# Eight-core two-layer attention and feed-forward kernel: fourteen more matmuls on zeros, and a new order of the jobs

## The chip, the cores and the metric

One Trainium2 chip, eight cores, each with two of the sixteen sequences. Every core runs the same program and they do not talk to one another. The metric is the device time of the slowest core, in microseconds, as the median of the runs.

## The reference

```python
x = x + attn_a(layernorm(x))      # 16 heads of 8, rotary q and k, softmax over all 512 keys
x = x + ffn(layernorm(x))         # layernorm again inside, 128 -> 512 -> 128, silu, int weights
x = x + attn_b(layernorm(x))
x = x + ffn(layernorm(x))         # x: (16, 512, 128) f32
...
scores  = einsum('bhqd,bhkd->bhqk', q, k) * HEAD_DIM ** -0.5
weights = softmax(scores, axis=-1)
attn    = einsum('bhqk,bhkd->bhqd', weights, v)
```

## The kernel before, in words

A core has four items (layer 0 of its two sequences, then layer 1 of them) of two halves each, u = 0 to 7. For a half the input is normalized (`ln_stat`, `ln_in`), transposed on TensorE (`x_t`, line 658), and multiplied with the weights of q and k (`qk`, line 790) and of v (`v`, line 801). q and k are rotated on VectorE or GpSimd and split into three bf16 parts of falling size, which SyncE writes to DRAM and reads back as stacks in which eight terms of a head lie on eight rows (`part_out`, `low_stack`, `high_stack`). For the first item two of the eight pairs of heads skip this trip: TensorE places their parts by matmuls with a table (`pick`, line 745), VectorE copies the q side (line 981) and ScalarE the k side (line 918).

The scores are computed twice. First for the maximum: job `max` m is two matmuls of 128x512 (`score_max`, line 687) and two reductions on VectorE of 128x512 (line 978). Four such jobs make a group; of the groups' maxima GpSimd makes bf16 parts (`split_max`, lines 1175 to 1182), TensorE transposes them (`max_t`, line 761), ScalarE copies them (line 876), and a small DMA (`rows_in`, line 495, on SyncE's queue or ScalarE's) puts them into the q stack as one more term. Then `exp` e computes the scores again with the maximum taken off (`score_exp`, line 704), ScalarE takes the exponential (line 864), and `pv` e sums with v (line 723). After sixteen of these a half goes through `o_copy`, `o_t`, `attn_t`, `out`, the second normalization (`post_stat`, `ln_post`), `h_t`, `fc1` (line 839), `silu` and `fc2` (line 848).

What sets the order of the work is the table `PLACES` (line 75): for each kind of job a list of places. `schedule()` (line 164) sorts all jobs by their place into `JOBS`, and each engine's block walks through `JOBS` and issues its share of every job. The places are used for nothing but this order, and each engine works its own list in order. The tables of PSUM banks (`vec_banks`, three banks read by VectorE; `act_banks`, four read by ScalarE) follow from the order as well.

The job `warm_up` (line 730) stands twice in the table, at places -64.15 and -29.81. TensorE waits there for `fill_ready`, that is for two memsets of VectorE, and then issues `WARM_UP[u]` (line 72) matmuls of 128x512 bf16 on the zero tile `fill` into `o_bank`, which nobody reads (line 734). Before the change the first `warm_up` issues none and the second 24:

```python
for _ in range(WARM_UP[u]):
    nc.tensor.matmul(o_bank[:, :], fill[:, 0, 0:P], fill[:, :, :].rearrange("p s n -> p (s n)"),
                     start=True, stop=True)
```

TensorE's list begins, before the change: x_t 0, x_t 1, qk 0, qk 1, warm_up 0, warm_up 1, pick 0 (k side), v 0, pick 0 (q side), pick 1 (q side), v 1, pick 1 (k side), max 0, x_t 2, max 1, qk 2, max 2, v 2, x_t 3, max 3, qk 3, max 4, v 3, max 5, max_t 0. VectorE's between the parts and the stacks: ln_stat 2, chunks, ln_stat 3, ln_in 2, pick 0, pick 1, ln_in 3, max 0, max 1, prepare, max 2, swap 2, max 3, max 4.

Of the kernel before, what the change touches and what calls it, by code (L numbers as in the profile page):

```python
# [74 lines left out]
PLACES = {
    ('warm_up',): (-64.15, -29.81),
    ('ln_stat',): (-265.87, -210.44, -83.85, -74.21, 45.71, 55.88, 73.25, 92.87),
    ('ln_in',): (-203.29, -202.99, -66.17, -14.70, 47.04, 55.94, 77.87, 95.02),
    ('x_t',): (-237.84, -198.84, 1.16, 3.04, 51.62, 58.41, 78.53, 96.16),
    ('pick_tables',): (-182.10,),  # L80
    ('qk',): (-116.70, -116.69, 1.72, 4.17, 52.36, 59.89, 82.33, 98.00),
    ('swap',): (-214.58, -21.48, 2.92, 8.83, 52.98, 59.97, 84.96, 98.42),
    ('rope',): (-160.38, -126.56, -41.82, -16.79, 50.27, 58.55, 82.72, 93.40),
    ('rope_sum',): (-152.98, -121.15, -37.14, 13.77, 50.83, 60.92, 85.72, 94.90),
    ('split_hi',): (-109.17, -83.79, 9.67, 13.82, 55.04, 61.62, 88.55, 101.63),
    ('split_rest',): (-117.26, -113.67, -10.89, 4.24, 51.98, 60.80, 92.35, 100.06),
    ('first_parts',): (-352.03,),
    ('split_mid',): (-101.99, -101.78, 11.33, 20.34, 55.75, 63.01, 92.44, 102.61),
    ('split_lo',): (-87.60, -87.59, 8.52, 10.36, 56.70, 61.87, 92.63, 101.58),
    ('other_parts',): (-340.21,),  # L90
    ('stack',): (-292.93, -228.50, -207.10),
    ('prepare',): (1.38,),
    ('pick', 1): (-29.64, -1.71),
    ('pick', 0): (-18.95, -18.77),
    ('max',): (0.30, 1.31, 2.30, 3.30, 4.30, 5.30, 6.30, 7.30, 8.30, 9.31, 10.31, 11.30, 12.30, 13.30, 14.31, 15.34,
# [9 lines left out]
    ('split_max',): (-55.48, -33.05, -9.73, -6.93, 10.33, 17.56, 24.00, 31.48, 39.12, 42.65, 44.74, 48.00, 49.52,  # L105
        53.04, 56.90, 63.83, 79.62, 82.40, 88.62, 92.01, 93.17, 93.18, 102.37, 104.11, 105.53, 105.54, 111.87, 114.27,
        124.34, 128.05, 133.01, 146.38),
    ('clear',): (-197.66, -74.42),
    ('max_t',): (5.69, 9.38, 13.70, 17.32, 22.81, 28.49, 30.70, 35.11, 41.38, 42.42, 47.05, 51.18, 54.91, 58.89, 62.85,
        71.09, 80.30, 84.71, 89.47, 93.00, 96.50, 102.77, 104.48, 109.83, 112.05, 117.10, 122.83, 124.42, 129.09,  # L110
        131.51, 135.70, 140.76),
    ('exp',): (8.74, 11.12, 11.15, 12.40, 12.47, 14.39, 14.85, 16.75, 18.94, 20.29, 20.32, 20.33, 22.54, 23.93, 24.39,
# [18 lines left out]
    ('part_out', 0): (None, None, -106.08, -1.43, 56.73, 62.10, 91.62, 99.33),  # L131
    ('weights',): (10.67, 12.32, 16.89, 18.04, 23.00),
    ('part_out', 1): (None, None, -32.36, 4.98, 57.07, 65.79, 93.42, 100.82),
    ('part_out', 2): (None, None, -5.18, 14.90, 58.87, 67.78, 97.32, 101.64),
    ('x_biased',): (25.41, 27.66, 33.94, 66.96, 103.19, 120.29, 120.30, 230.30),
    ('low_stack',): (None, 23.32, 60.99, 98.19),
    ('o_copy',): (26.69, 42.20, 57.39, 76.98, 101.65, 119.19, 132.93, 207.95),
    ('o_t',): (28.21, 43.78, 58.66, 78.55, 103.11, 123.64, 140.44, 171.20),
    ('high_stack', 0): (None, 27.52, 69.36, 107.60),
    ('attn_t',): (28.65, 45.34, 59.75, 80.18, 103.38, 124.32, 144.74, 217.46),  # L140
    ('high_stack', 1): (None, 33.18, 72.92, 109.41),
    ('out',): (30.71, 47.15, 59.94, 80.46, 103.82, 125.88, 152.63, 230.63),
    ('high_stack', 2): (None, 39.21, 83.00, 111.25),
    ('post_stat',): (30.85, 47.83, 60.14, 80.90, 104.89, 130.05, 155.32, 231.68),
    ('ln_post',): (41.59, 49.86, 61.69, 82.82, 105.12, 130.63, 156.71, 246.41),
    ('x2_base',): (33.52, 49.01, 66.83, 91.26, 108.26, 143.50, 213.68, 335.51),
    ('h_t',): (40.61, 51.24, 63.07, 84.41, 112.29, 131.79, 226.53, 266.14),
    ('fc1', 0): (43.62, 53.27, 65.84, 86.02, 114.98, 133.87, 232.85, 268.91),
    ('silu', 0): (43.85, 53.73, 67.43, 87.30, 115.67, 134.45, 239.73, 262.66),
    ('fc1', 1): (44.87, 53.77, 66.95, 88.18, 116.31, 134.52, 253.38, 283.53),  # L150
    ('silu', 1): (44.73, 54.96, 67.86, 89.65, 116.73, 135.74, 256.31, 289.04),
    ('fc2', 0): (45.03, 55.55, 68.70, 90.09, 123.83, 203.83, 259.73, 324.56),
    ('fc2', 1): (45.63, 55.79, 72.58, 92.50, 125.37, 253.53, 296.77, 338.18),
    ('layer_weights',): (30.57,),
# [1128 lines left out]
```

## Time and profile before

| | |
|---|---|
| median of 3 runs | 262.99 us (261.63 to 263.15) |
| the profiled execution | 263.14 us |
| its span, slowest core (core 2) | 261.4 us |
| spans of the eight cores | 257.2 to 261.4 us |

The span runs from the first to the last instruction of a core; the execution's own time is 1.7 us longer. PE is TensorE, PEld its weight loads, DVE VectorE, ACT ScalarE, POOL GpSimd, SPq and ACTq the queues that issue DMAs. A row of a timeline gives start, duration, engine, line, operation, tiles and count, and in brackets the idle time before it with what ended it.

### The profile page before, as it was taken

The page shows a single profiled execution, that of the slowest core. Times are in us where ns is not written, and L with a number is a line of the kernel's source. Part 1 is how long each engine was busy: PE and PEld are TensorE (multiplying, and loading weights), DVE is VectorE, ACT ScalarE, POOL GpSimd, SP SyncE. Part 2 cuts the span into 40 slices and gives each one's busy share as a digit, 9 for nine tenths or more (in the row PEclk, how much of TensorE's full clock was granted, in tenths as well). Part 3 has the DMA queues.
Part 4 walks back from the last instruction along what each step waited for, and adds up shares of the span by engine and source line. Part 5 has one row for each costly group of instructions (what it writes and reads, how often), then busy time and mean ns, then how long its engine had stood idle before and what let it go on. Part 6 is the DMA issues. An engine that isn't in the chain of part 4 may idle for free.

```text
span 261.4 us, 6525 instructions; the slowest of 8 cores (257.2 to 261.4 us)
## 1 busy us (share of the span) xinstructions
PE 232.1 (89%) x2352; PEld 120.9 (46%) x2352; DVE 218.1 (83%) x451; ACT 177.2 (68%) x241; POOL 128.7 (49%) x278
## 2 busy tenths in 40 slices
PE   0799657899999999999989999979899999999886
PEld 0645322334434745644644455324235354544586
DVE  2599889999999998978569999978799998992353
ACT  1444427779877587798774657766778887989431
POOL 4103463478591168758851575365435131451861
PEclk9999957999999999999999999999999999999999
DMA  6535836056420000326520302355500000000011
GB/s 116 156 85 133 225 118 196 22 163 182 124 72 15 4 4 1 87 61 162 146 83 3 83 4 61 102 144 145 143 23 3 4 1 5 25 1 4 4 30 30
DMA packets 32231, 19.40 MB, mean 74 GB/s; under 512 B 1732, under 2 KB 31560, under 8 KB 32200
## 3 DMA queue, kind: packets, MB, share of 16 engines
q1 hardware_dynamic: 32008, 18.92, 26.8%
q8 instruction: 19, 0.31, 0.5%
q14 instruction: 12, 0.10, 0.2%
q10 hardware_dynamic: 192, 0.07, 0.1%
HBM read 11.05 MB, written 7.67 MB: 72 GB/s over the span
## 4 chain that ended last, share of the span: by engine, by line
PE 54%; DVE 24%; DMA 8%; issue 7%; ACT 3%; SPq 1%; ACTq 1%; POOL 0%; DVEq 0%
PE o_bank L723 18%; DVE neg_max L978 18%; PE vec_bank L687 10%; PE act_bank L704 9%; PE vec_bank L848 5%; PE act_bank L839 4%; DMA qk_stack<-max_rows 3%; DMA qk_stack<-qk_dram 2%; DMA x_all<-in_x 2%; PE act_bank L658 2%; DMA qk_dram<-parts 2%; PE vec_bank L821 1%; PE act_bank L834 1%; PE act_bank L761 1%; PE vec_bank L770 1%
## 5 line engine op out<-in xcount | busy, mean ns | idle before, releaser
L978 DVE TENSOR_REDUCE neg_max<-vec_bank 128x1 f32<-128x512 f32 x256 | 162.5, 684 | 10.3 <-PE vec_bank L687 9.2
L864 ACT ACTIVATE probs<-act_bank 128x1024 f32<-128x1024 f32 x128 | 126.7, 1022 | 34.4 <-PE act_bank L704 33.2
L723 PE MATMUL o_bank<-probs,v_sb 128*32 128x256 f32 x1024 | 75.4, 389 | 0.4 <-ACT probs L864 0.4
L687 PE MATMUL vec_bank<-qk_stack 64*128 64x512 bf16 x256 | 51.5, 393 | 12.7 <-DVE neg_max L978 8.6
L704 PE MATMUL act_bank<-qk_stack 64*128 64x256 bf16 x512 | 48.1, 275 | 2.6 <-ACT probs L864 1.1
L1175 POOL CAST max_parts<-neg_max 128x8 bf16<-128x8 f32 x32 | 6.2, 195 | 65.2 <-DVE neg_max L978 65.1
L687 PEld LDWEIGHTS vec_bank<-qk_stack 64*128 64x128 bf16 x256 | 14.7, 93 | 46.7 <-DVE neg_max L978 34.3
L723 PEld LDWEIGHTS o_bank<-probs,v_sb 128*32 128x32 f32 x1024 | 24.5, 108 | 24.5 <-issue 15.0
L704 PEld LDWEIGHTS act_bank<-qk_stack 64*128 64x128 bf16 x512 | 20.9, 95 | 28.0 <-issue 11.1
L839 PE MATMUL act_bank<-hT,ints 128*128 128x128 f32 x128 | 17.0, 276 | 0.4 <-ACT hT L937 0.4
L839 PEld LDWEIGHTS act_bank<-hT,ints 128*128 128x128 f32 x128 | 16.7, 192 | 1.4 <-ACT hT L937 0.8
L848 PE MATMUL vec_bank<-ints,act_sb 128*128 128x128 f32 x128 | 17.0, 281 | 0.0
L848 PEld LDWEIGHTS vec_bank<-ints,act_sb 128*128 128x128 f32 x128 | 15.2, 191 | 1.5 <-issue 1.1
L943 ACT ACTIVATE fc_t<-act_bank 128x512 f32<-128x512 f32 x16 | 9.6, 597 | 8.4 <-PE act_bank L839 7.8
L1022 DVE SCALAR_TENSOR_TENSOR act_sb<-fc_t,act_bank 128x512 f32<-128x512 f32 x16 | 10.9, 681 | 4.1 <-ACT fc_t L943 4.1
L876 ACT COPY max_rows<-act_bank 16x256 bf16<-16x256 bf16 x32 | 11.3, 354 | 4.2 <-PE act_bank L761 4.2
L1217 POOL TENSOR_SCALAR h<-x,mv_post,rstd_post 128x128 f32<-128x128 f32 x16 | 12.7, 798 | 0.2
L1110 POOL TENSOR_SCALAR var_in<-mv_in 128x2 f32<-128x2 f32 x8 | 1.9, 233 | 19.0 <-DVE mv_in L958 18.9
L658 PE MATMUL act_bank<-ident,xn 128*128 128x128 f32 x16 | 3.9, 332 | 8.0 <-DVE xn L506 8.0
L1009 DVE TENSOR_TENSOR x<-vec_bank,x_biased 128x256 f32<-128x256 f32 x8 | 3.4, 422 | 7.8 <-PE vec_bank L821 6.8
L1202 POOL TENSOR_SCALAR var_post<-mv_post 128x2 f32<-128x2 f32 x8 | 1.5, 191 | 16.6 <-DVE mv_post L958 16.4
L488 POOL TENSOR_TENSOR parts<-swapped,parts 128x512 bf16<-128x512 f32 x6 | 6.9, 1158 | 5.0 <-DVE parts L482 5.0
(100 smaller groups left out, 279.4 us busy)
## 6 DMA issues: line engine op xcount, KB each, us to landing
qk_stack<-qk_dram SPq DMA_DIRECT2D x10, 512.0 KB, 5.2
qk_dram<-parts SPq DMA_DIRECT2D x20, 192.0 KB, 2.4
qk_stack<-qk_dram SPq DMA_DIRECT2D x4, 384.0 KB, 3.7
qk_dram<-parts SPq DMA_DIRECT2D x12, 128.0 KB, 2.1
qk_dram<-parts SPq DMA_DIRECT2D x3, 288.0 KB, 4.0
rows_sb<-in_row_t SPq DMA_DIRECT2D x1, 704.0 KB
trig<-in_trig_t SPq DMA_DIRECT2D x2, 256.0 KB, 4.8
qk_stack<-qk_dram SPq DMA_DIRECT2D x2, 256.0 KB, 5.4
```

The lines of the kernel that those rows point to most:

```text
L658: mm = nc.tensor.transpose(dst[:, r * P:(r + 1) * P], src[:, r, :], ident[:, :])
L687: mm = nc.tensor.matmul(banks[s], q_stack[item % 2][rows, 2 * g + a, qt * P:(qt + 1) * P], k_stack[item % 2][rows, 2 * g + a, :], start=Tr ...
L704: mm = nc.tensor.matmul(banks[s][:, a * HT:(a + 1) * HT], k_stack[item % 2][rows, 2 * g + a, kc * P:(kc + 1) * P], q_stack[item % 2][rows, ...
L723: mm = nc.tensor.matmul(o_bank[32 * j:32 * j + 32, HT * pair:HT * pair + HT], v_sb[item % 2][:, kc, col:col + VCOLS], probs[:, e % PBUF, s ...
L839: mm = nc.tensor.matmul(bank[:, c * P:(c + 1) * P], w1[:, c * P:(c + 1) * P], hT[:, u % 2, r * P:(r + 1) * P], start=False, stop=c == FC - ...
L848: mm = nc.tensor.matmul(bank[:, 0:P], act_sb[:, u % 2, r, c * P:(c + 1) * P], w2[:, c, :], start=c == 0, stop=c == FC - 1)
L864: nc.scalar.activation(probs[:, u % PBUF].rearrange("p s a n -> p (s a n)"), act_bank[:, first:first + 2, :].rearrange("p s n -> p (s n)") ...
L876: nc.scalar.copy(max_rows[:, u % 2, :], bank[0:MAX_ROWS, :]).then_inc(act_read, 1)
L943: nc.scalar.activation(fc1_t[:, job[2], :], act_bank[:, ACT_BANK[job]][:, :], ACT.Tanh, scale=0.5).then_inc(tanh_done, 1)
L978: nc.vector.tensor_reduce(neg_max[:, n % 2, qt, s:s + 1, a], vec_bank[:, VEC_BANK["max", u, s], :], AX_X, ALU.max, negate=True).then_inc(v ...
L1022: nc.vector.scalar_tensor_tensor(out=act_sb[:, u % 2, i, :], in0=fc1_t[:, i, :], scalar=1.0, in1=act_bank[:, ACT_BANK["fc1", u, i]][:, :], ...
L1217: nm = nc.gpsimd.tensor_scalar(h0[:, r, :], x1[:, u % 2, r, :], mv_post[:, u % 2, r, 0:1], rstd_post[:, u % 2, 0, r:r + 1], ALU.subtract, ...
```

## The change

`WARM_UP` goes from `(0, 24)` to `(14, 24)`, and nearly every list of `PLACES` gets new numbers. No function changes.

```diff
-WARM_UP = (0, 24)
+WARM_UP = (14, 24)
...
     ('warm_up',): (-64.15, -29.81),
-    ('ln_stat',): (-265.87, -210.44, -83.85, -74.21, 45.71, 55.88, 73.25, 92.87),
-    ('ln_in',): (-203.29, -202.99, -66.17, -14.70, 47.04, 55.94, 77.87, 95.02),
-    ('x_t',): (-237.84, -198.84, 1.16, 3.04, 51.62, 58.41, 78.53, 96.16),
...
-    ('qk',): (-116.70, -116.69, 1.72, 4.17, 52.36, 59.89, 82.33, 98.00),
...
-    ('pick', 1): (-29.64, -1.71),
-    ('pick', 0): (-18.95, -18.77),
...
+    ('ln_stat',): (-328.97, -273.81, -87.20, -85.40, 46.28, 56.27, 74.57, 93.02),
+    ('ln_in',): (-239.44, -197.89, -15.08, -14.68, 46.40, 56.36, 75.22, 93.68),
+    ('x_t',): (-267.77, -210.51, 0.54, 1.07, 50.09, 59.30, 79.49, 95.04),
...
+    ('qk',): (-124.13, -124.12, 2.02, 3.81, 51.46, 59.72, 84.17, 96.66),
...
+    ('pick', 1): (-27.74, -8.51),
+    ('pick', 0): (-28.13, -21.01),
```

The places of `warm_up` itself stay. Sorted, the new table gives these orders.

TensorE: x_t 0, x_t 1, qk 0, qk 1, warm_up 0, warm_up 1, pick 0 (q side), pick 0 (k side), v 0, pick 1 (q side), pick 1 (k side), v 1, max 0, x_t 2, x_t 3, max 1, qk 2, max 2, v 2, max 3, qk 3, max 4, max_t 0, max 5, v 3. Further on 323 of its 512 jobs stand at another position, most of them one to three jobs away.

VectorE, at the head: `prepare` (a copy of 0.22 us) goes ahead of the parts' last steps; then ln_stat 2, ln_stat 3, pick 0, chunks, pick 1, ln_in 2, ln_in 3, max 0, max 1, max 2, max 3, swap 2, max 4. Later the small jobs (`out`, `split_mid`, `bias_out`, `fc2`) move by one to three `max` jobs.

ScalarE: `clear` 0 goes behind `split_hi` 0 and 1; `max_t` 4, 5, 7, 13, 16, 18, 19, 21 to 23 and 28 are copied some exponentials earlier, 6, 8 and 24 some later.

SyncE's queue: `high_stack` 1 in its parts 1 and 2 goes ahead of `max_t` 6 and 7, part 2 of `high_stack` 2 ahead of `max_t` 16, part 0 of `high_stack` 1 behind `max_t` 5, part 2 of `high_stack` 3 behind `max_t` 25; `layer_weights` goes from ahead of `max_t` 6 to behind `max_t` 10.

GpSimd: `weights` 0 goes ahead of `split_rest` 3 and `split_max` 3; `split_max` 5 and 7 to 9 and 21, `x_biased` and `x2_base` move by one or a few jobs.

## Rows read from the trace of the kernel before

**Rows 1.** Spans and clocks of three of the eight cores.

```profile
core 2: 261.4 us, clock 0.980
...
core 4: 257.2 us, clock 0.987
...
core 7: 260.9 us, clock 0.980
```

**Rows 2.** The page's busy time, share of span and instructions by engine.

```profile
PE 232.1 (89%) x2352; PEld 120.9 (46%) x2352; DVE 218.1 (83%) x451; ACT 177.2 (68%) x241; POOL 128.7 (49%) x278
```

**Rows 3.** The chain that ended last, core 2: start, duration, what.

```profile
9.36 1.72 PE vec_bank L790 x4
...
25.08 4.54 DMA qk_stack<-qk_dram
...
168.75 6.25 DMA qk_stack<-max_rows
```

**Rows 4.** Timeline of PE, core 2, to 26 us.

```profile
13.64 5.34 PE L734 MATMUL o_bank<-fill 128*128 128x512 bf16 x24
19.41 0.81 PE L745 MATMUL act_bank<-parts,picker 128*128 128x512 bf16 x3 [0.43 <-DVE parts L488]
...
22.98 0.39 PE L687 MATMUL vec_bank<-qk_stack 64*128 64x512 bf16 x2
...
24.62 1.13 PE L790 MATMUL act_bank<-xnT,w_sb 128*128 128x256 f32 x4
```

**Rows 5.** Line 734 alone: duration of one matmul (min/median/max), first and last start.

```profile
L734 PE MATMUL o_bank<-fill x24: 379/379/379, 13.6 to 18.6; 128*128 128x512 bf16 x24
```

**Rows 6.** Timeline of DVE, core 2, from the parts to max 4.

```profile
17.98 1.28 DVE L488 TENSOR_TENSOR parts<-swapped,parts 128x512 bf16<-128x512 f32 x2
...
21.76 1.28 DVE L981 CAST qk_stack<-vec_bank 128x512 bf16<-128x512 f32 x2
22.96 0.59 DVE L506 TENSOR_SCALAR xn<-x_all,mv_in,rstd_in 128x128 f32<-128x128 f32 x2
23.47 2.53 DVE L978 TENSOR_REDUCE neg_max<-vec_bank 128x1 f32<-128x512 f32 x4
...
27.32 0.72 DVE L1068 STREAM_SHUFFLE swapped<-lin 128x512 f32<-128x512 f32 x1
27.94 1.27 DVE L978 TENSOR_REDUCE neg_max<-vec_bank 128x1 f32<-128x512 f32 x2
30.09 1.29 DVE L978 TENSOR_REDUCE neg_max<-vec_bank 128x1 f32<-128x512 f32 x2 [0.88 <-PE vec_bank L687]
```

**Rows 7.** Timeline of DVE on core 4.

```profile
27.43 3.16 DVE L978 TENSOR_REDUCE neg_max<-vec_bank 128x1 f32<-128x512 f32 x5
```

**Rows 8.** Timeline of DVE on core 7.

```profile
30.37 1.94 DVE L978 TENSOR_REDUCE neg_max<-vec_bank 128x1 f32<-128x512 f32 x3 [0.60 <-PE vec_bank L687]
```

**Rows 9.** Windows of PE, core 2: stretch, length, busy (count), granted clock, DMA share, GB/s.

```profile
31.00:42.00 11.00, 7.27 (x42) 0.53 0.39 116
42.00:261.40 219.40, 204.25 (x2220) 1.00 0.23 63
```

**Rows 10.** Line 687 alone, 32 to 42 us, with who waited for it.

```profile
L687 PE MATMUL vec_bank<-qk_stack x14: 579/602/606, 32.2 to 41.5; 64*128 64x512 bf16 x14
...
  DVE neg_max L978: 0.9, 5
```

**Rows 11.** The first maxima's rows: issue on ACTq, and the SyncE job that waits for their landing.

```profile
31.96 1.19 ACTq L495 DMA_DIRECT2D qk_stack<-max_rows  x1
...
34.64 0.33 SPq L609 DMA_DIRECT2D bias_rows<-in_fc_b  x1
```

**Rows 12.** Timeline of PE at 175 us: what the late rows cost it.

```profile
175.05 0.39 PE L704 MATMUL act_bank<-qk_stack 64*128 64x256 bf16 x4 [1.12 <-DMA qk_stack<-max_rows]
```

**Rows 13.** Timeline of SyncE's queue, 83 to 101 us: the rows of max_t 8 to 11.

```profile
83.70 17.01 SPq L495 DMA_DIRECT2D qk_stack<-max_rows  x4
```

**Rows 14.** Timeline of PE: qk 4.

```profile
101.27 1.13 PE L790 MATMUL act_bank<-xnT,w_sb 128*128 128x256 f32 x4
```

More of the change, by code:

```diff
@@ L71 @@
 JOINED_EXP = True
-WARM_UP = (0, 24)
+WARM_UP = (14, 24)
 PLACES = {
     ('warm_up',): (-64.15, -29.81),
-    ('ln_stat',): (-265.87, -210.44, -83.85, -74.21, 45.71, 55.88, 73.25, 92.87),
-    ('ln_in',): (-203.29, -202.99, -66.17, -14.70, 47.04, 55.94, 77.87, 95.02),
-    ('x_t',): (-237.84, -198.84, 1.16, 3.04, 51.62, 58.41, 78.53, 96.16),
-    ('pick_tables',): (-182.10,),
-    ('qk',): (-116.70, -116.69, 1.72, 4.17, 52.36, 59.89, 82.33, 98.00),
[L82 to L92, printed above, removed]
-    ('pick', 1): (-29.64, -1.71),
-    ('pick', 0): (-18.95, -18.77),
-    ('max',): (0.30, 1.31, 2.30, 3.30, 4.30, 5.30, 6.30, 7.30, 8.30, 9.31, 10.31, 11.30, 12.30, 13.30, 14.31, 15.34,
[9 rows of a table removed]
[L105 to L112, printed above, removed]
[8 rows of a table removed]
-    ('constants',): (-154.81, -152.56),
[9 rows of a table removed]
[L131 to L154, printed above, removed]
@@ new lines @@
+    ('ln_stat',): (-328.97, -273.81, -87.20, -85.40, 46.28, 56.27, 74.57, 93.02),
+    ('ln_in',): (-239.44, -197.89, -15.08, -14.68, 46.40, 56.36, 75.22, 93.68),
+    ('x_t',): (-267.77, -210.51, 0.54, 1.07, 50.09, 59.30, 79.49, 95.04),
+    ('pick_tables',): (-179.84,),
+    ('qk',): (-124.13, -124.12, 2.02, 3.81, 51.46, 59.72, 84.17, 96.66),
+    ('swap',): (-181.73, -42.37, 3.66, 8.52, 52.47, 60.16, 84.77, 98.07),
+    ('rope',): (-166.24, -142.53, -39.96, -32.96, 50.94, 59.95, 83.79, 94.54),
@@ new lines @@
+    ('rope_sum',): (-153.14, -135.11, -34.24, 13.00, 53.54, 61.26, 87.13, 94.61),
+    ('split_hi',): (-142.81, -116.66, 9.89, 13.91, 56.10, 61.93, 87.57, 100.42),
+    ('split_rest',): (-129.28, -105.49, -25.64, -22.26, 54.72, 63.56, 88.83, 100.85),
+    ('first_parts',): (-327.00,),
+    ('split_mid',): (-95.26, -94.01, 13.73, 19.20, 57.15, 62.72, 91.58, 102.09),
+    ('split_lo',): (-93.77, -92.28, -22.64, -17.06, 57.55, 66.68, 89.22, 103.71),
+    ('other_parts',): (-305.39,),
+    ('stack',): (-258.90, -220.43, -194.66),
@@ new lines @@
+    ('prepare',): (-129.14,),
+    ('pick', 1): (-27.74, -8.51),
+    ('pick', 0): (-28.13, -21.01),
+    ('max',): (0.30, 1.31, 2.30, 3.30, 4.30, 5.30, 6.30, 7.30, 8.30, 9.31, 10.31, 11.30, 12.30, 13.30, 14.32, 15.34,
[9 rows of a table added]
+    ('split_max',): (-48.18, -37.89, -31.22, -19.92, -18.31, -4.76, 7.98, 13.72, 36.04, 38.36, 45.79, 49.55, 49.56,
+        53.85, 59.14, 68.34, 80.19, 82.82, 87.54, 88.59, 93.33, 96.72, 104.54, 109.22, 114.64, 117.16, 117.17, 122.16,
+        126.84, 153.60, 153.71, 169.67),
+    ('clear',): (-114.01, -78.75),
@@ new lines @@
+    ('max_t',): (4.69, 9.39, 13.63, 18.96, 22.03, 26.32, 30.79, 34.33, 39.66, 43.33, 46.98, 50.78, 54.48, 57.77, 62.64,
+        69.36, 79.09, 85.25, 89.09, 91.89, 95.36, 101.55, 103.38, 108.64, 113.53, 117.28, 122.06, 125.45, 127.80,
+        131.72, 136.04, 141.46),
+    ('exp',): (9.20, 11.20, 12.01, 12.02, 12.92, 15.12, 15.82, 15.83, 19.18, 19.85, 20.50, 21.57, 22.68, 23.30, 24.36,
[8 rows of a table added]
+    ('constants',): (-175.27, -173.37),
[9 rows of a table added]
+    ('part_out', 0): (None, None, -135.98, -135.97, 54.64, 61.27, 86.66, 97.94),
@@ new lines @@
+    ('weights',): (-22.48, -11.36, -2.87, -2.35, -1.68),
+    ('part_out', 1): (None, None, -24.52, 3.82, 55.17, 63.95, 89.85, 105.11),
+    ('part_out', 2): (None, None, -9.33, 13.27, 59.26, 67.67, 93.01, 106.02),
+    ('x_biased',): (0.70, 16.01, 39.54, 71.10, 71.11, 91.94, 159.86, 185.87),
+    ('low_stack',): (None, 23.08, 61.06, 95.22),
+    ('o_copy',): (26.88, 43.29, 58.69, 76.44, 102.20, 118.24, 132.74, 230.64),
+    ('o_t',): (27.59, 43.84, 59.29, 79.06, 103.12, 123.58, 139.92, 207.64),
@@ new lines @@
+    ('high_stack', 0): (None, 27.66, 68.41, 109.40),
+    ('attn_t',): (28.91, 45.63, 59.58, 79.88, 103.42, 126.03, 142.49, 244.71),
+    ('high_stack', 1): (None, 29.08, 73.55, 111.38),
+    ('out',): (29.45, 46.30, 59.97, 80.75, 104.99, 126.60, 184.12, 252.45),
+    ('high_stack', 2): (None, 33.96, 78.93, 121.32),
+    ('post_stat',): (29.77, 47.91, 60.21, 81.24, 105.18, 126.99, 186.01, 256.13),
+    ('ln_post',): (34.25, 49.91, 61.34, 83.74, 113.90, 131.22, 190.14, 279.78),
+    ('x2_base',): (36.15, 52.92, 68.95, 88.16, 116.87, 183.56, 223.14, 351.28),
@@ new lines @@
+    ('h_t',): (39.10, 51.36, 63.34, 84.70, 113.47, 132.29, 251.67, 296.87),
+    ('fc1', 0): (43.36, 52.87, 67.06, 86.26, 114.53, 134.16, 264.50, 299.83),
+    ('silu', 0): (43.91, 53.35, 63.90, 86.82, 115.56, 135.23, 258.81, 311.67),
+    ('fc1', 1): (44.92, 53.73, 68.05, 87.23, 115.99, 135.15, 290.42, 333.99),
+    ('silu', 1): (44.85, 54.81, 67.78, 89.59, 116.43, 135.60, 301.01, 320.73),
+    ('fc2', 0): (44.93, 55.37, 70.18, 89.61, 124.11, 237.96, 295.35, 396.97),
+    ('fc2', 1): (45.97, 55.61, 73.56, 92.79, 131.23, 290.68, 357.12, 399.72),
@@ L155 @@
+    ('layer_weights',): (49.33,),
     ('store', 0): (None, None, None, None, 129.46, 145.46, 161.46, 177.46),
     ('store', 1): (None, None, None, None, 129.47, 145.47, 161.47, 177.47),
-    ('chunks',): (-83.20,),
-    ('v_column',): (-67.86,),
-    ('bias_out',): (27.84, 80.70),
+    ('chunks',): (-24.18,),
+    ('v_column',): (-74.60,),
+    ('bias_out',): (19.07, 69.19),
 }
```

52 rows, old and new, of the table PLACES are left out of this document.

## The prediction

> **What bounds the kernel now.** I read the cores first, then the chain, then the timelines of the head. The eight cores run the same program, and the slowest sets the time: core 2 with 261.4 us, then core 7 with 260.9 [rows 1]. PE is busy 89% of the span and DVE 83% [rows 2]. The chain in order of time says where each bounds: the load of x, then the first halves' preparation, then the trip of the parts through DRAM, then from 30 to about 70 us almost only DVE's reductions, and from 70 us on mostly PE. So a delay of DVE's stream of maxima near 30 us has nothing ahead of it that could swallow it, and PE, which takes over as the bound, gets its exponentials later by the same amount.
>
> The cores show that this is so. They differ in when they start job max 4, the first that needs the stack read back from DRAM. On core 4 its first reduction begins after two reductions of a run of five that lasts 3.16 us, at about 27.43 + 1.27 = 28.70 us; on core 2 at 30.09, on core 7 at 30.37 [rows 6 to 8]. Core 4 ends at 257.2, the other two at 261.4 and 260.9 [rows 1]. 1.4 to 1.7 us later at the head goes with 3.7 to 4.2 us later at the end; the sign and the least of it, one for one, is what I use.
>
> **The fourteen matmuls.** Where they run is decided by the table. `warm_up` 0 stands at -64.15, while x_t 0 and 1 move to -267.77 and -210.51, and qk 0 and 1 to -124. So they don't come ahead of the first transposition. They come behind qk 1, directly ahead of the 24, and PE works 38 in a row.
>
> - One matmul lasts 379 ns, but they overlap: 24 of them take 5.34 us, so a start every (5.34 - 0.38) / 23 = 0.216 us [rows 4, 5]. Fourteen more are 3.02 us.
> - Before the change PE sat idle for 0.43 us ahead of the first pick, for VectorE's last parts; the next start after the last warm-up would have come at 13.64 + 24 x 0.216 = 18.82, the pick starts at 19.41 [rows 4]. With 38 the next start comes at 21.84. The pick is late by 2.43 us; 0.59 us of the 3.02 lie in that gap.
> - From there to max 0 PE's new order has the same four picks and two v. VectorE's has more in front: both copies of the picks now come ahead of ln_in 2 and ln_in 3. Pick 0 (q side), pick 0 (k side), v 0 and pick 1 (q side) are 3 x 0.216 three times and 0.45 for v, with 0.17 us until the last has drained, so pick 1 is there at 21.84 + 0.65 + 0.65 + 0.45 + 0.65 + 0.17 = 24.4. One copy (half of 1.28) and two normalizations (0.55 and 0.51 from start to start) put the first reduction at 26.15. It was at 23.47 [rows 6]: 2.7 us late, 0.25 us of it from the new order.
> - Max 0 to 3 are eight reductions, 2.53 us per four, hence 31.2, and swap 2, now behind max 3, takes 0.62 until 31.85. Before, max 4 had to wait: DVE stood idle for 0.88 us until the stack's DMA (25.08 + 4.54 = 29.62) and PE's two matmuls were done, and it began at 30.09 [rows 3, 6]. That wait is swallowed, as the DMA depends on nothing that moves except `prepare` (0.22 us, now ahead of some of the parts), and it would land at 29.9 at the latest. So max 4 is late by 31.85 - 30.09 = 1.76 us on core 2. The maxima of the first group are ready 31.2 - 29.21 = 2.0 us later; they feed the first exponentials.
> - On core 7, with 0.60 us idle there, it comes out at about 2.0, and on core 4, with none, at 2.6 [rows 7, 8]. That evens the cores a little, but none passes core 2: 260.9 + 2.0 is 262.9, and 261.4 + 1.76 is 263.2.
>
> So the head costs 1.8 us. The bounds: nothing, if something behind took the whole of it back, and 3.0, if none of the warm-ups were covered.
>
> **The clock.** In the head the first four matmuls of qk take 1.72 us, four of the same size at 24.62 us only 1.13 [rows 3, 4]. That is the engine after standing idle. The added matmuls come behind these and can't help them. A second slow spell lies at 31 to 42 us: granted clock 0.53 as a mean, so for about 10 us the lower level of 1.2 GHz, after a stretch in which PE had little but two short matmuls for each pair of reductions [rows 9]. A matmul of line 687 there takes 602 ns, where a pair side by side took 0.39 us at 22.98, and DVE waits five times for it, 0.9 us in all [rows 4, 10]. The thin stretch itself, from qk 3 to exp 0, moves by 2 us and keeps its length, since DVE paces both its ends. So I put the effect of the change on this spell at nothing, with -0.9 and +0.9 as bounds (the spell gone, or twice as long).
>
> The Trainium skill says, on the page "TensorE: Matmul & The Clock Gate", section on the HAM clock gate, that the throttled clock is the default and that activity releases it. By that rule more dummy matmuls would be a gain wherever they keep PE from cooling, and the change would then be worth up to those 0.9 us; this trace agrees with the rule in that the slow spell follows the thin stretch, but shows the dummies 12 us ahead of it with PE at the full clock in between.
>
> **The new order.** From 42 us to the end PE has 219.4 - 204.3 = 15.1 us of idle time [rows 9]; this is all that any order could win. One edit points at a wait that I can see: the rows of `max_t` 20, issued at 168.75, took 6.25 us to land since a stack load of 512 KB was issued just before, and PE stood for 1.12 us [rows 3, 12]. In the new order that transposition comes one exponential and one sum earlier on PE. It may pass the load, or not. The other edits exchange jobs of one engine that are one to three apart; each wait that they end has another one close behind. From below nothing bounds it but a few such swaps in the wrong direction. I take a gain of 0.3 us, a quarter of the one wait that I can name, with -2.6 and +3.6 as ends, worked out with the rivals. `layer_weights`, moved behind `max_t` 10, then goes out ahead of the last of the four rows that SyncE issues from 83.70 to 100.71, one group of maxima (some 5 us) before it, and is first read by qk 4, at 101.27 [rows 13, 14]; I count that as covered.
>
> **The sum.** 263.14 (the profiled execution) + 1.8 (head) + 0 (clock) - 0.3 (order) = 264.6. The median of the runs lies 0.15 below the profiled execution, so for the median 264.5 us, 0.6% slower. A measurement of this kernel can't tell less than about 1%, 2.6 us, from no change, and this lies inside.
>
> **Rivals.**
>
> *The order wins more than the head costs.* If it removes the 1.12 us and another 3.3 of the 15.1 us of PE's idle time, the sum is 263.0 + 1.8 - 4.4 = 260.4, the edge of faster; with 2.6 in all it is 262.2. For it: the swaps are many (323 positions on PE), and PE is the bound after 70 us. Against it: PE is at 204.3 of 219.4 us, 93%, there already. Chance 0.18, half of it beyond the edge.
>
> *The slow spell goes.* 264.5 - 0.9 = 263.6. For it: the head has PE busy for 3 us more before the thin stretch. Against it: the dummies were there before, and PE was at the full level from them to 31 us anyway. Chance 0.08.
>
> *The change does what its title says*, and the fourteen run ahead of x_t 0. At the half clock one start takes 0.43, fourteen 6.0 us; from about 1.3 us, when the memsets are done, that ends at 7.3, and the first transposition began at 7.50, so it would be free. The head then saves the 0.59 on qk: 263.0 - 0.6 = 262.4. The table speaks against it. Chance 0.02.
>
> *Rows behind stack loads*, the rival on the slower side. SyncE's list now has parts 1 and 2 of `high_stack` 1 ahead of the rows of `max_t` 6 and 7, and part 2 of `high_stack` 2 ahead of those of `max_t` 16. With free queues rows land 34.64 - 31.96 = 2.7 us after their issue, behind a load after 6.25: 3.6 us more [rows 3, 11]. It decides from the point where the load is issued less than that ahead of the rows, and the group's first exponential follows them within four others. PE then stands between 1.1 us (as at 175 us) and 3.6. Two such waits at the lower price make 266.7, one at the full price 268.1. Against it: SyncE waits for the rows' copy in between, which may let the load finish. Chance 0.24.
>
> **How the numbers follow.** The forecast has the remaining 0.48, and by itself reaches from 263.4 to 265.8. One in six of it lies above 265.6, that is 0.08; with 0.20 of the rival of the rows, slower by over 1% gets 0.28. Faster by over 1% gets half of the first rival and a little of the others: 0.11. Within 1% the rest, 0.61. The range leaves out the far half of the first rival and the far end of the last: 261.3 to 267.2.
>
> **What would show it.** Line 734 with 38 matmuls from 13.6 us, behind line 790; the first pick near 21.8, with no idle time before it; the first reduction near 26.2, max 4 near 31.9 without an idle DVE; the slow spell again some 10 us long; PE's idle time behind 42 us within 1 us of 15.1. Line 734 starting near 1.3 us, or PE's idle time lower by over 2 us, would prove the forecast wrong.

## The result

Over nine runs the changed kernel took 264.72 us (264.01 to 266.96), the kernel before 262.87 us (260.64 to 264.19) on the same chip. The ratio is 1.0097, with a 95% interval of 1.0065 to 1.0129: slower by 2.5 us, between 1.7 and 3.4. That is at the edge of the 1% that was called measurable. The forecast of 264.5 us stood 1.5 us above the kernel before, a little under this interval as a difference.

In some executions two or more of the cores run at a lower granted clock for a long stretch, and the time is some 10 us longer or more; every ratio below compares executions without that.

The profiled execution is the longest of the nine, 266.96 us, so its span stands 2.2 us higher than a median one would. The spans and clocks of the cores of [rows 1]:

```profile
core 2: 265.2 us, clock 0.961
...
core 4: 260.6 us, clock 0.978
...
core 7: 262.1 us, clock 0.966
```

The page's busy time, as [rows 2]:

```profile
PE 237.2 (89%) x2358; PEld 124.6 (47%) x2366; DVE 219.6 (83%) x451; ACT 177.0 (67%) x241; POOL 128.2 (48%) x278
```

PE is busy for 5.1 us more. Fourteen starts are 3.0 of them; the rest goes with the clock, whose mean fell on core 2 from 0.980 to 0.961. (The tile `fill` isn't all zeros: lines 948 and 949 set its first half to 0.0 and its second to 1.0. The weights come from the first half, so the products are zeros.) The timeline of PE on core 2, as [rows 4]:

```profile
7.15 0.69 PE L658 MATMUL act_bank<-ident,xn 128*128 128x128 f32 x2 [0.51 <-DVE xn L506]
7.63 5.23 PE L790 MATMUL vec_bank<-xnT,w_sb 128*128 128x256 f32 x16
12.70 8.37 PE L734 MATMUL o_bank<-fill 128*128 128x512 bf16 x37
20.91 0.81 PE L745 MATMUL vec_bank<-parts,picker 128*128 128x512 bf16 x3
21.55 0.81 PE L745 MATMUL act_bank<-parts,picker 128*128 128x512 bf16 x3
```

Line 734 follows line 790, in one row (one record of the 38 is missing: the weight loads are 38). There is no "[idle <-releaser]" behind the first pick: it waits for nothing but the dummies. The timeline of DVE on core 2, as [rows 6]:

```profile
21.75 0.69 DVE L981 CAST qk_stack<-vec_bank 128x512 bf16<-128x512 f32 x1 [2.09 <-PE vec_bank L745]
...
24.10 1.10 DVE L506 TENSOR_SCALAR xn<-x_all,mv_in,rstd_in 128x128 f32<-128x128 f32 x4
25.12 5.17 DVE L978 TENSOR_REDUCE neg_max<-vec_bank 128x1 f32<-128x512 f32 x8
30.22 0.72 DVE L1068 STREAM_SHUFFLE swapped<-lin 128x512 f32<-128x512 f32 x1
30.84 5.05 DVE L978 TENSOR_REDUCE neg_max<-vec_bank 128x1 f32<-128x512 f32 x8
```

DVE now idles for 2.09 us until the first pick is done, and from 25.12 us on it doesn't idle: the eight reductions, the shuffle and max 4 are one row behind the other, where before 0.88 us stood open ahead of max 4. The first dummy starts 0.9 us earlier in this execution (12.70 against 13.64), so the delays are read from it: the first pick 8.21 us after it (5.77 before), max 0 12.42 (9.83), max 4 18.14 (16.45). They are 2.4, 2.6 and 1.7 us.

Windows of PE on core 2 (stretch, length, busy, granted clock, DMA share, GB/s), as [rows 9]:

```profile
35.00:42.00 7.00, 5.62 (x36) 0.53 0.41 131
42.00:44.00 2.00, 1.47 (x18) 1.00 0.96 294
44.00:51.00 7.00, 4.97 (x38) 0.57 0.57 157
42.00:265.20 223.20, 206.20 (x2209) 0.97 0.22 61
```

From 42 us to the end of the span PE's idle time is 223.20 - 206.20 = 17.0 us, 1.9 more than before; one wait at 138 us, shown further below, is 2.6 of it. In after_again, the same kernel measured once more, it is 220.90 - 207.97 = 12.9 us on core 2.

What is new are the first rows. On core 2 the clock is at its lower level, 1.2 GHz, for nearly 7 us twice, with the full level of 2.4 GHz between. By the granted clock of windows of 1 us, the lower level lasts 17 us without a break on five of the eight cores (0, 1, 5, 6 and 7), 14 us in two pieces on cores 2 and 3, and 10 in two pieces on core 4. In the kernel before it was one piece of 10 us on six cores and of 7 on two. Core 2 has a third such piece of 7 us behind the wait at 138 us, and so the lowest mean clock of the eight.

### The profile page after: what moved, and what is told of

Read it like the earlier page. It is cut to its first block, busy times and chain, and to the rows that moved or that the text cites. A ratio compares the mean times of both kernels' runs of the same rounds, so it can differ in the third digit from the quotient of the medians.

```text
span 265.2 us, 6544 instructions; the slowest of 8 cores (260.3 to 265.2 us)
## 1 busy us (share of the span) xinstructions
PE 237.2 (89%) x2358; PEld 124.6 (47%) x2366; DVE 219.6 (83%) x451; ACT 177.0 (67%) x241; POOL 128.2 (48%) x278
## 4 chain that ended last, share of the span: by engine, by line
PE 56%; DVE 23%; DMA 7%; issue 6%; ACT 5%; POOL 2%; SPq 1%; ACTq 0%; POOLq 0%; DVEq 0%
DVE neg_max L978 17%; PE o_bank L723 16%; PE vec_bank L687 10%; PE act_bank L704 7%; PE vec_bank L848 5%; PE act_bank L839 4%; DMA qk_stack<-max_rows 4%; PE o_bank L734 3%; ACT probs L864 2%; DMA qk_stack<-qk_dram 2%; PE vec_bank L790 2%; PE act_bank L658 2%; PE act_bank L790 2%; PE vec_bank L821 1%; PE vec_bank L770 1%
## 5 line engine op out<-in xcount | busy, mean ns | idle before, releaser
L723 PE MATMUL o_bank<-probs,v_sb 128*32 128x256 f32 x1024 | 77.5, 401 | 0.0
L687 PE MATMUL vec_bank<-qk_stack 64*128 64x512 bf16 x256 | 52.2, 399 | 9.5 <-DVE neg_max L978 7.6
L704 PE MATMUL act_bank<-qk_stack 64*128 64x256 bf16 x512 | 49.3, 282 | 4.8 <-DMA qk_stack<-max_rows 3.7
L723 PEld LDWEIGHTS o_bank<-probs,v_sb 128*32 128x32 f32 x1024 | 25.9, 111 | 24.6 <-issue 16.1
L704 PEld LDWEIGHTS act_bank<-qk_stack 64*128 64x128 bf16 x512 | 21.7, 96 | 27.4 <-issue 9.2
L927 ACT CAST parts<-rope_a 128x512 bf16<-128x512 f32 x8 | 4.9, 617 | 8.0 <-DVE rope_a L470 6.2
L456 POOL TENSOR_TENSOR rope_a<-lin,trig 128x512 f32<-128x512 f32 x6 | 7.6, 1273 | 5.2 <-ACT lin L904 5.2
L761 PE MATMUL act_bank<-ident_bf,max_parts 128*16 128x128 bf16 x64 | 8.9, 222 | 1.3 <-issue 1.1
```

Of the source, the lines that this page charges most:

```text
L687: mm = nc.tensor.matmul(banks[s], q_stack[item % 2][rows, 2 * g + a, qt * P:(qt + 1) * P], k_stack[item % 2][rows, 2 * g + a, :], start=Tr ...
L704: mm = nc.tensor.matmul(banks[s][:, a * HT:(a + 1) * HT], k_stack[item % 2][rows, 2 * g + a, kc * P:(kc + 1) * P], q_stack[item % 2][rows, ...
L723: mm = nc.tensor.matmul(o_bank[32 * j:32 * j + 32, HT * pair:HT * pair + HT], v_sb[item % 2][:, kc, col:col + VCOLS], probs[:, e % PBUF, s ...
```

## The experiments

Each kernel was timed in five rounds against the kernel before on the same chip. Beside the ratio I give the mean of the eight cores' spans against the same mean of the kernel before, since the time is that of one core of eight, a different one from execution to execution.

### The fourteen alone, and the order alone

**warm14_old_order**: the kernel before with the added matmuls.

```diff
-WARM_UP = (0, 24)
+WARM_UP = (14, 24)
```

> The old table of places, with the fourteen matmuls. Theory (the fourteen delay the first pick by 2.4 us and the delay passes to the end one for one): the pick comes 2.4 us later from the start of line 734 and this kernel takes 1.8 to 2.4 us more than the one before, 264.7 to 265.3. Rival (the new order carries the loss): within 0.5 us of the one before. The slow spell of the clock should keep its 10 us by the theory; a second rival, that the warm-ups displace and lengthen it, expects over 15 us of slow clock here.

264.11 against 262.38 us, ratio 1.0074 (1.0048 to 1.0099): +1.9 us; the cores' mean +2.0. The timelines of PE and of DVE on core 2:

```profile
14.52 8.37 PE L734 MATMUL o_bank<-fill 128*128 128x512 bf16 x38
22.72 0.59 PE L745 MATMUL act_bank<-parts,picker 128*128 128x512 bf16 x2
...
30.58 0.72 DVE L1068 STREAM_SHUFFLE swapped<-lin 128x512 f32<-128x512 f32 x1
31.19 1.92 DVE L978 TENSOR_REDUCE neg_max<-vec_bank 128x1 f32<-128x512 f32 x3
```

Max 4 follows the shuffle and max 3 without a gap here too, and the mean clock stays at 0.980 to 0.987 on all cores of the profiled execution: the fourteen don't lengthen the slow spell.

**warm28_old_order**: the same with 28, to see whether the head's delay reaches the end whole.

```diff
-WARM_UP = (0, 24)
+WARM_UP = (28, 24)
```

> The old table with 28 matmuls in place of fourteen ahead of the 24, behind qk 1. Theory (the delay of the first pick passes to the end one for one): another 14 x 0.216 = 3.0 us on top of the 1.9 that fourteen cost, so 4.9 us above the kernel before, 267.3. Rival (work behind the head takes part back): under 4 us above it. Third (PE's fixed work is added, and the clock gains): under 3 us above it.

267.99 against 263.09 us, ratio 1.0172 (1.0124 to 1.0221): +4.5 us; the cores' mean +4.8. The second fourteen cost 4.5 - 1.9 = 2.6 us by the ratios and 4.8 - 2.0 = 2.8 by the means, where fourteen starts are 3.0. The first fourteen cost less, since gaps lay in their way. Nearly all of a delay here reaches the end.

**new_order_warm0**: the changed kernel without the fourteen.

```diff
-WARM_UP = (14, 24)
+WARM_UP = (0, 24)
```

> The new table of places without the fourteen matmuls. Theory (head delay from the matmuls, order worth -0.3): 262.6, within 0.5 us of the one before, slow clock some 10 us. Rival (the new order holds VectorE up near 43 us and keeps the clock low until 52): 264 or more, with 17 us of slow clock and the addition of line 470 for half 3 at 1.3 us instead of 0.68.

262.41 us, ratio 1.0008 (0.9976 to 1.0040): +0.2 us, the cores' mean -0.1. The order as a whole is worth nothing that can be measured: the time is the theory's. The other two signs are the rival's. The clocks are 0.961 to 0.967, and the spell lasts 17 us on seven cores and 14 on one, so the order lengthens it by itself; and the addition of line 470 for half 3 takes 1.29 to 1.50 us. DVE on core 2, where the first dummy starts at 12.70 us:

```profile
27.74 0.72 DVE L1068 STREAM_SHUFFLE swapped<-lin 128x512 f32<-128x512 f32 x1
28.35 3.82 DVE L978 TENSOR_REDUCE neg_max<-vec_bank 128x1 f32<-128x512 f32 x6
```

Max 4 comes 15.65 us behind the first dummy, 0.8 less than the 16.45 of the kernel before: without any added matmul the new order already has no idle time ahead of it. So in the new order the fourteen meet no such gap, and on core 2 they add 18.14 - 15.65 = 2.5 us there, where the old order lets 1.7 through.

**after_again**: the changed kernel once more, on the chip of warm28_old_order.

> The kernel after, unchanged, beside the others of this call: 1.9 us above the kernel before if the first measurement holds. Against it the small jobs' share is read: with small_jobs_back at 1.0 to 1.2 us above the kernel before, they are worth 0.8.

265.29 against 263.09 us, ratio 1.0087 (1.0054 to 1.0120): +2.3 us, the cores' mean +2.9.

### The fourteen where the title puts them

**front_new_order**: the changed kernel, with `warm_up` 0 ahead of everything that PE does.

```diff
-    ('warm_up',): (-64.15, -29.81),
+    ('warm_up',): (-400.0, -29.81),
```

> The kernel after, with the place of the first warm-up moved ahead of every other, so that the fourteen run ahead of the first transposition. They should start near 1.3 us and end before x is normalized, and line 790's first four matmuls should take near 1.13 us instead of 1.72. Theory: 0.6 us less than the new order without the matmuls, and 2.4 to 3.0 less than the kernel after. If the engine has cooled again when x comes, it equals the new order without them.

260.15 us, ratio 0.9920 (0.9886 to 0.9953): 2.1 us faster than before, the cores' mean 1.3 less, and some 4.5 us faster than the changed kernel. It was expected to save 0.6 us against new_order_warm0 and saves 2.3 by the medians and 1.2 by the cores' means. The timeline of PE on core 4, its slowest:

```profile
1.32 4.90 PE L734 MATMUL o_bank<-fill 128*128 128x512 bf16 x14 [1.32 <-DVE fill L949]
6.75 0.41 PE L658 MATMUL act_bank<-ident,xn 128*128 128x128 f32 x2 [0.54 <-DVE xn L506]
7.92 0.44 PE L658 MATMUL act_bank<-ident,xn 128*128 128x128 f32 x2 [0.76 <-DVE xn L506]
8.20 3.62 PE L790 MATMUL vec_bank<-xnT,w_sb 128*128 128x256 f32 x16
11.65 5.34 PE L734 MATMUL o_bank<-fill 128*128 128x512 bf16 x24
```

And of new_order_warm0, on core 2:

```profile
6.02 0.66 PE L658 MATMUL act_bank<-ident,xn 128*128 128x128 f32 x2 [6.02 <-DVE xn L506]
7.19 0.69 PE L658 MATMUL act_bank<-ident,xn 128*128 128x128 f32 x2 [0.51 <-DVE xn L506]
7.67 5.19 PE L790 MATMUL vec_bank<-xnT,w_sb 128*128 128x256 f32 x16
12.70 5.34 PE L734 MATMUL o_bank<-fill 128*128 128x512 bf16 x24
```

The 24 dummies start 11.65 - 6.75 = 4.9 us behind the first transposition instead of 12.70 - 6.02 = 6.7: this stretch is 1.8 us shorter, and what is shorter in it are TensorE's own operations. (The clock row reads 1.00 in both heads; the level is read from the durations, 0.41 and 0.66 us for the same two transpositions.) Over the eight cores the stretch is 4.46 to 4.91 us against 6.15 to 7.54. The sixteen matmuls of line 790 take 3.62 to 3.69 us on all eight cores, where in new_order_warm0 they took 4.67 to 6.05.

The fourteen aren't free everywhere. On core 4 they end ahead of the first transposition. On cores 1, 2, 5 and 7 they last 5.49 to 5.92 us, and the first transposition waits for nothing but them:

```profile
1.32 5.67 PE L734 MATMUL o_bank<-fill 128*128 128x512 bf16 x14 [1.32 <-DVE fill L949]
6.83 0.60 PE L658 MATMUL act_bank<-ident,xn 128*128 128x128 f32 x4
```

That is core 1, where VectorE begins the first normalization at 5.06 us. In new_order_warm0 the transposition follows that start by 0.75 us, here by 1.77, so 1.0 us is given back there. In the mean of the eight cores the 24 begin 1.4 us earlier than in new_order_warm0.

The long spell is in this fastest kernel too: 17 us on five cores, 14 on one and 10 on two.

**front_new_again**: the same kernel on another chip.

> The new order with the fourteen ahead of the first transposition, once more. If the drop of the clock that all executions of front_old_order and front_small_back had on some of their cores comes from the early matmuls, it shows here as well, with 271 us; if it came from the old order or the small jobs, this kernel stays at 260.2 us. The undisturbed cores should again end 1.3 us ahead of those of the kernel before.

In 9 of 14 executions some cores ran at a lower clock and the time went to about 272 us. The five others took 260.02 to 263.18 us, ratio 0.9966 (0.9918 to 1.0013), a gain of 0.9 us whose interval includes none. The cores that kept their clock had a mean of 257.73 us against 258.86, 1.1 less, where 1.3 was expected. Line 790 took 3.62 to 3.69 us on seven cores of the profiled execution, but 5.30 on core 4, with a granted clock of 0.50 from 9 to 12 us: the fourteen don't keep the full level every time.

**front_old_order**: the kernel before with the fourteen in front, `WARM_UP = (14, 24)` and the edit above.

> The old order, with the fourteen matmuls ahead of the first transposition. In the new order this place saved 1.8 us between the first transposition and the start of the 24. If that is the head alone, it saves the same here: 260.6 us, 1.7 less than the kernel before. Rival: the clock's spell near 32 to 42 us moves or grows and takes part of it back, under 1 us saved.

271.32 us as a median; in every execution some cores fell to a mean clock near 0.88, so that no ratio can be given. The cores that kept their clock had a mean of 257.38 us against 258.57, 1.2 us less. Windows of PE on core 5:

```profile
40.00:80.00 40.00, 38.65 (x400) 0.80 0.44 121
80.00:120.00 40.00, 39.90 (x382) 0.81 0.08 21
...
200.00:255.00 55.00, 53.02 (x622) 1.00 0.02 6
```

Here the clock is 0.81 in every 2 us between 42 and 110 us, neither of the two levels, and stays there until 170, in stretches in which PE is busy for over 96%. It isn't the spell after a thin stretch.

### Three small jobs

In the changed kernel one addition of VectorE in half 3 (line 470, rope_sum) lasts about twice as long as before (1.29 to 1.51 us against 0.68), on all eight cores. The timeline of DVE and of POOL on core 2 of the changed kernel:

```profile
43.40 1.51 DVE L470 TENSOR_TENSOR rope_a<-rope_a,rope_b 128x512 f32<-128x512 f32 x1
44.83 1.28 DVE L978 TENSOR_REDUCE neg_max<-vec_bank 128x1 f32<-128x512 f32 x2
...
43.19 1.16 POOL L476 TENSOR_TENSOR swapped<-rope_a,parts 128x512 f32<-128x512 f32 x1
...
45.65 0.61 PE L687 MATMUL vec_bank<-qk_stack 64*128 64x512 bf16 x2 [1.54 <-DVE neg_max L978]
```

The last row is PE's: it stands for 1.54 us until the delayed reduction frees its bank. In the kernel before, on the same core:

```profile
44.61 0.68 DVE L470 TENSOR_TENSOR rope_a<-rope_a,rope_b 128x512 f32<-128x512 f32 x1
```

**small_jobs_back**: the changed kernel, with rope_sum 3 back behind max 13, split_mid 2 back between max 11 and 12, and split_rest 2 ahead of split_max 2 on GpSimd.

```diff
-    ('rope_sum',): (-153.14, -135.11, -34.24, 13.00, 53.54, 61.26, 87.13, 94.61),
+    ('rope_sum',): (-153.14, -135.11, -34.24, 13.50, 53.54, 61.26, 87.13, 94.61),
...
-    ('split_mid',): (-95.26, -94.01, 13.73, 19.20, 57.15, 62.72, 91.58, 102.09),
+    ('split_mid',): (-95.26, -94.01, 11.50, 19.20, 57.15, 62.72, 91.58, 102.09),
...
-    ('split_max',): (-48.18, -37.89, -31.22, -19.92, -18.31, -4.76, 7.98, 13.72, 36.04, 38.36, 45.79, 49.55, 49.56,
+    ('split_max',): (-48.18, -37.89, -24.00, -19.92, -18.31, -4.76, 7.98, 13.72, 36.04, 38.36, 45.79, 49.55, 49.56,
```

> The kernel after, with three small jobs of the first item put back where they stood: split_rest 2 ahead of split_max 2 on GpSimd, split_mid 2 behind max 11 and rope_sum 3 behind max 13 on VectorE. Rival of the clock and the order: line 470 for half 3 takes 0.68 us again, PE has no gap near 44 us, the slow spell ends near 42 to 45 us, and the time falls by 0.8 to 1.5 us against the kernel after. Theory of the head alone: no change, within 0.4 us of the kernel after.

263.59 against 262.38 us, ratio 1.0036 (1.0009 to 1.0063): +0.9 us, the cores' mean +1.7. The addition takes 0.68 us again on five cores and 0.86 to 0.95 on the three others. Against the two ratios of the changed kernel (+2.5 and +2.3, each from another set of executions) the three jobs are worth 1.4 to 1.6 us, against its cores' mean of +2.9 they are worth 1.2. The slow spell is 17 us long on four cores and 10 on the four others. It got shorter too: over all executions a core's mean clock is near 0.98 or above in 50 of 96 cases, where it is in 23 of 136 in the two sets of the changed kernel.

**small_jobs_moved_old**: the reverse, in the kernel before.

```diff
-    ('rope_sum',): (-152.98, -121.15, -37.14, 13.77, 50.83, 60.92, 85.72, 94.90),
+    ('rope_sum',): (-152.98, -121.15, -37.14, 13.00, 50.83, 60.92, 85.72, 94.90),
...
-    ('split_rest',): (-117.26, -113.67, -10.89, 4.24, 51.98, 60.80, 92.35, 100.06),
+    ('split_rest',): (-117.26, -113.67, -9.00, 4.24, 51.98, 60.80, 92.35, 100.06),
...
-    ('split_mid',): (-101.99, -101.78, 11.33, 20.34, 55.75, 63.01, 92.44, 102.61),
+    ('split_mid',): (-101.99, -101.78, 13.73, 20.34, 55.75, 63.01, 92.44, 102.61),
```

> The old order without the fourteen, with the three small jobs of the first item where the new table has them: split_rest 2 behind split_max 2, rope_sum 3 between max 12 and 13, split_mid 2 behind max 13. If their meeting on VectorE and GpSimd is what costs: line 470 for half 3 takes 1.3 to 1.5 us instead of 0.68 and the time rises by 0.8 to 1.5 us. If small_jobs_back gained by something else of the new order, no change within 0.4 us.

264.19 against 261.96 us, ratio 1.0071 (1.0013 to 1.0128): +1.9 us (0.3 to 3.4, from five executions), the cores' mean +1.3. The addition, on DVE, and the one on POOL that it meets, on core 4:

```profile
42.77 1.18 DVE L470 TENSOR_TENSOR rope_a<-rope_a,rope_b 128x512 f32<-128x512 f32 x1
...
42.25 1.16 POOL L476 TENSOR_TENSOR swapped<-rope_a,parts 128x512 f32<-128x512 f32 x1
```

So both directions agree: moved back they win about 1.3 us, moved alone they lose about as much. Both edits move three jobs at once. The addition itself is 0.5 to 0.8 us longer; the rest can be PE's gap behind it, the clock that falls after the gap (on core 2 of the changed kernel, from about 45 us on) or one of the other two jobs. That wasn't separated.

### Does the slow spell cost anything?

**item0_pe_old**: the changed kernel, with the places of the first item's exponentials and their sums (exp and pv 0 to 31) and of max_t 0 to 7 from the table before.

```diff
-    ('max_t',): (4.69, 9.39, 13.63, 18.96, 22.03, 26.32, 30.79, 34.33, 39.66, 43.33, 46.98, 50.78, 54.48, 57.77, 62.64,
+    ('max_t',): (5.69, 9.38, 13.70, 17.32, 22.81, 28.49, 30.70, 35.11, 39.66, 43.33, 46.98, 50.78, 54.48, 57.77, 62.64,
...
-    ('exp',): (9.20, 11.20, 12.01, 12.02, 12.92, 15.12, 15.82, 15.83, 19.18, 19.85, 20.50, 21.57, 22.68, 23.30, 24.36,
+    ('exp',): (8.74, 11.12, 11.15, 12.40, 12.47, 14.39, 14.85, 16.75, 18.94, 20.29, 20.32, 20.33, 22.54, 23.93, 24.39,
...
```

> The kernel after, with the places of exp 0 to 31, pv 0 to 31 and max_t 0 to 7 from the old table. If TensorE's new order in the first item is what keeps its clock low until 52 us, the slow spell falls back to some 10 us and the time by 0.5 to 1.5 us against the kernel after; if the small jobs of VectorE do it, the spell keeps its 17 us and the time stays within 0.4 us.

266.48 us, ratio 1.0155 (1.0113 to 1.0198), the cores' mean +4.7: the gain that was expected didn't come. The clocks came back to 0.974 to 0.987, so the spell did shorten, to 7 to 10 us on seven of the eight cores, and yet the kernel is slower than the changed one. The mix made waits of its own; PE on core 7 (the lines stand 18 lower in this file, so 669 is 687):

```profile
48.21 0.39 PE L669 MATMUL vec_bank<-qk_stack 64*128 64x512 bf16 x2 [1.37 <-DVE neg_max L960]
...
49.74 0.39 PE L669 MATMUL vec_bank<-qk_stack 64*128 64x512 bf16 x2 [0.70 <-DVE neg_max L960]
...
53.96 0.22 PE L743 MATMUL act_bank<-ident_bf,max_parts 128*16 128x128 bf16 x1 [1.27 <-POOL max_parts L1164]
```

It doesn't isolate the spell. With front_new_order it shows only that the spell's length doesn't put these kernels in order: 17 us on most cores of the fastest, mostly 7 in one of the slowest. Cores of one kernel can be compared as well, since their mean clocks differ. In after_again the 38 cores at 0.967 have a mean span of 262.1 us and the 12 at 0.980 one of 260.8, in small_jobs_back 42 cores 260.7 and 47 cores 259.7: 1.0 to 1.3 us more with the longer spell. In front_new_order both groups (56 and 12 cores) have 256.9 and 256.8, in new_order_warm0 257.8 and 258.2. So a price of about 1 us in some of these kernels isn't ruled out. This mixture of the two orders within the first item is worse than either order.

### Putting the parts together

**front_small_back**: front_new_order with the three small jobs moved back.

> Both edits that gained: the fourteen ahead of the first transposition, and the three small jobs back. If they add, the 2.2 us below the kernel before and the 1.1 to 1.6 of the small jobs make 258.8 to 259.3 us. If both gains are one and the same time on TensorE, it stays at 260.1.

271.21 us; some cores fell to the low clock in every execution, so there is no ratio. The cores that kept theirs had a mean of 256.41 us against 258.57, 2.2 less. Together with front_new_order's mean (1.3 less, on another chip) the small jobs are worth about 0.9 us more. The 258.8 to 259.3 us can't be tested on this.

**front8_small_back**: the same with eight matmuls in front instead of fourteen.

```diff
-WARM_UP = (14, 24)
+WARM_UP = (8, 24)
```

> Eight matmuls in place of fourteen ahead of the first transposition, with the three small jobs back. If fewer early matmuls leave the cores' clock alone, it lands at 259 to 260 us. If TensorE has cooled by the time x is normalized, the head gains nothing and it lands at 261.4 to 261.8 us. If the drop on some cores comes again, 271 us.

261.80 against 263.09 us, ratio 0.9953 (0.9924 to 0.9982): 1.2 us faster than before, at the upper end of what was expected for a TensorE that has cooled; one of 13 executions had the clock drop (275.13 us). PE's timeline on core 1:

```profile
1.32 3.59 PE L734 MATMUL o_bank<-fill 128*128 128x512 bf16 x8 [1.32 <-DVE fill L949]
6.12 0.41 PE L658 MATMUL act_bank<-ident,xn 128*128 128x128 f32 x2 [1.20 <-DVE xn L506]
7.02 0.44 PE L658 MATMUL act_bank<-ident,xn 128*128 128x128 f32 x2 [0.50 <-DVE xn L506]
7.30 3.62 PE L790 MATMUL vec_bank<-xnT,w_sb 128*128 128x256 f32 x16
```

and on core 0:

```profile
7.20 0.41 PE L658 MATMUL act_bank<-ident,xn 128*128 128x128 f32 x2 [2.37 <-DVE xn L506]
8.37 0.69 PE L658 MATMUL act_bank<-ident,xn 128*128 128x128 f32 x2 [0.76 <-DVE xn L506]
8.85 4.90 PE L790 MATMUL vec_bank<-xnT,w_sb 128*128 128x256 f32 x16
```

After 2.37 us of idle time the first transposition still runs at the full level, the second doesn't. Line 790 took 3.62 us on two cores of eight and 4.90 to 5.98 on the other six. How soon x comes doesn't decide it alone: on core 4 the first transposition begins at 5.72 us, after only 0.81 us of idle time, and takes 0.66 us, the duration without any dummies.

## Why the prediction came out as it did

**The place of the fourteen** was right: they run behind qk 1, ahead of the 24.

**The head** was right in mechanism and size. The first pick was forecast 2.43 us late, max 0 2.7, max 4 1.76 on core 2; measured from the first dummy it is 2.44, 2.59 and 1.69. What the head loses reaches the end nearly whole, as the second fourteen show. The 1.7 us are the two edits together. By new_order_warm0 the order alone brings max 4 0.8 us forward on core 2, and the fourteen then add 2.5.

**The clock** step missed. It said that the thin stretch "moves by 2 us and keeps its length", and so the spell. The stretch got shorter: on core 2 it went from 27.45 to 35.47 us, 8.0 us, and now goes from 28.92 to 35.82, 6.9 us. The spell got longer, from 7 to 10 us to between 10 and 17, by the new order alone, as new_order_warm0 shows. Why this order keeps TensorE at the lower level longer, or brings it back there, wasn't settled; the three small jobs have a part in it, as small_jobs_back shows. What the spell costs stays open too, since no run changed it and nothing else; the step's bound of 0.9 us for a spell twice as long was neither borne out nor refuted. The rival that the spell would go is refuted.

**The order** behind the head was put at -0.3 us. Measured alone, the order as a whole is worth +0.2 (-0.6 to +1.0), but that includes its gain of 0.8 us at the head of core 2. So behind the head it costs about 1.0 us there, a size and a sign that the step didn't have, though well inside its ends of -2.6 and +3.6. The reasoning behind it was wrong in one place: "the other edits exchange jobs of one engine that are one to three apart; each wait that they end has another one close behind". Three of them, among them the one that puts an addition of VectorE beside one of GpSimd, cost about 1.3 us, which is as much as is missing here. That these three are all of it wasn't tried.

**The sum.** Forecast +1.5 us, measured +2.5 and +2.3. The head was forecast at 1.8 and is 1.7, so the missing 0.8 to 1.0 us lies behind it, in the terms of the order and the clock, which were -0.3 and 0 and came to 2.5 - 1.7 = +0.8 or 2.3 - 1.7 = +0.6 together. The runs with one of the two edits give 1.9 + 0.2 = 2.1, less than both at once: in the new order the fourteen cost 2.5 - 0.2 = 2.3 us by the ratios and 2.9 + 0.1 = 3.0 by the cores' means, against 1.9 and 2.0 in the old one, where they met the idle time of the stack's wait. How the rest divides between order and clock is left open. That the median came within 0.2 us of the forecast is partly luck: it owes something to the kernel before, which ran 0.1 us faster in the comparison, and to the difference between a paired ratio and two medians (264.72 - 262.87 = 1.85).

**The rivals.** *The order wins more* is refuted by new_order_warm0. *The change does what its title says* was rightly held unlikely for this table, but its price was too small: with the fourteen in front I had 262.4 us, a gain of 0.6, and front_new_order gained 2.1 on one chip and 0.9 (-0.3 to 2.2) on another. The step counted only the 0.59 us of qk's first four matmuls; the clock stayed low for more of the sixteen. *Rows behind stack loads* shows on core 2 of the profiled execution:

```profile
138.01 0.61 PE L704 MATMUL act_bank<-qk_stack 64*128 64x256 bf16 x4 [2.63 <-DMA qk_stack<-max_rows]
```

All such waits there add up to 3.7 us, against 1.1 before, and behind this one the clock stays at its lower level for 7 us. In the profile of after_again they are 1.3 us on the same core, while the kernel was as slow. So they go with that execution's 2.2 us above its median, and the result doesn't need them.

**The signs.** Line 734 behind line 790, and, counted from its start, the first pick, the first reduction and max 4, came as foretold. Two didn't: the slow spell, and PE's idle time behind 42 us, which was to stay within 1 us of 15.1 and was 17.0 and 12.9 us on core 2 in the two profiles.

## What to carry to other kernels

Where jobs are sorted by places, sort them and see what each engine gets; a title or a comment may name a spot where nothing is put. Dummy matmuls can pay in a stretch in which the engine waits for its first data, if they end before the data come; behind it they delay what is queued in order, one for one but for the gaps in their way. An order that closes such a gap makes them dearer, so the two edits can't be priced apart and added. When a two-input VectorE operation is moved, look at what GpSimd does in the same microsecond, and time an early warm-up in many executions on more than one chip before taking it.
